# Half of a radial network moved from the count stage into the second edge pass of a two-layer graph network

**Profiler page.** The page is one execution under the profiler, slowest core; times in us unless marked ns, Lnnn a source line. Parts: engine busy times, 40 slices in busy tenths (PEclk is TensorE's granted clock), DMA queues, the critical chain, the costliest instruction groups (busy, mean ns, idle before and its releaser), DMA issues.

```text
span 2210.8 us, 54241 instructions
## 1 busy us (share of the span) xinstructions
PE 1766.3 (80%) x14326; PEld 1427.8 (65%) x14326; DVE 1787.6 (81%) x7877; ACT 1524.3 (69%) x3485; POOL 1185.5 (54%) x1159
## 2 busy tenths in 40 slices
PE   5979999999999888889857787759997777777100
PEld 3657777777777667667656666648886777777100
DVE  6778888888888777777668888849997999999664
ACT  3767777777777576676756667649996999999100
POOL 2116767666666377777657777754440211112576
PEclk9989999999999999999978999979998999999655
DMA  4686666666666566666546666657775888887785
GB/s 158 242 209 219 218 210 220 212 226 214 222 214 210 162 142 148 147 144 147 114 90 116 120 122 119 113 146 244 246 244 171 289 287 288 289 288 268 255 266 176
DMA packets 209488, 437.47 MB, mean 198 GB/s; under 512 B 51948, under 2 KB 90377, under 8 KB 209418
## 3 DMA queue, kind: packets, MB, share of 16 engines
q1 hardware_dynamic: 136730, 361.16, 47.2%
q0 software_dynamic: 59584, 74.91, 18.2%
q10 hardware_dynamic: 13104, 0.61, 0.7%
HBM read 220.08 MB, written 219.00 MB: 199 GB/s over the span
## 4 chain that ended last, share of the span: by engine, by line
PE 42%; issue 15%; ACT 13%; POOL 12%; DMA 8%; DVE 6%; SPq 1%; ACTq 0%; DVEq 0%; POOLq 0%
PE bank L792 17%; ACT hb L1063 7%; PE bank L772 6%; POOL x_tab L513 4%; POOL big L502 4%; PE bank L788 3%; DMA big<-x_tab,idx 3%; PE bank L751 2%; POOL msg_tab L513 2%; ACT ht L1212 2%; PE bank L914 2%; PE bank L924 2%; DMA x_tab<-addb,sidx 2%; DMA out_dram<-hb,final_idx 2%; POOL out_dram L570 2%
## 5 line engine op out<-in xcount | busy, mean ns | idle before, releaser
L1319 DVE BATCH_NORM_STATS2 st<-big 128x6 f32<-128x256 f32 x882 | 315.1, 412 | 117.5 <-DMA big<-x_tab,idx 75.7
L792 PE MATMUL bank<-w_sb,ht 128*128 128x256 f32 x1568 | 391.7, 393 | 0.0
L792 PEld LDWEIGHTS bank<-w_sb,ht 128*128 128x128 f32 x1568 | 282.4, 190 | 75.3 <-issue 44.7
L772 PE MATMUL bank<-ident,hb 128*128 128x128 f32 x1568 | 211.0, 278 | 89.5 <-ACT hb L1063 74.9
L502 POOL DMA_INDIRECT big<-x_tab,idx x196 | 193.0, 985 | 137.3 <-ACT h L1063 61.8
L772 PEld LDWEIGHTS bank<-ident,hb 128*128 128x128 f32 x1568 | 177.7, 142 | 118.8 <-issue 83.5
L557 POOL TENSOR_TENSOR big<-big,bias 128x256 f32<-128x256 f32 x98 | 71.6, 731 | 323.1 <-ACT hb L1063 283.4
L481 POOL DMA_INDIRECT node_edge<-node_tab,idx x196 | 188.3, 961 | 67.5 <-issue 59.0
L1024 ACT ACTIVATE hb<-big,rs 128x256 f32<-128x256 f32 x392 | 207.5, 590 | 19.6 <-DVE rs L1342 16.8
L1063 ACT ACTIVATE hb<-big,rs 128x256 f32<-128x256 f32 x392 | 213.2, 591 | 1.4 <-DVE rs L1342 1.4
L513 POOL DMA_INDIRECT x_tab<-addb,sidx x98 | 156.1, 1593 | 87.1 <-ACT addb L1069 57.7
(11 more groups left out here) (241 smaller groups left out, 4518.3 us busy)
## 6 DMA issues: line engine op xcount, KB each, us to landing
big<-in_x_dram SPq DMA_DIRECT2D x97, 512.0 KB, 3.8
x_tab<-x1b SPq DMA_DIRECT2D x97, 512.0 KB
big<-x_tab SPq DMA_DIRECT2D x97, 512.0 KB, 3.8
out_dram<-x1b SPq DMA_DIRECT2D x97, 512.0 KB, 2.9
x_odd<-x1b SPq DMA_DIRECT2D x48, 512.0 KB
big<-x_odd SPq DMA_DIRECT2D x48, 512.0 KB, 3.8
msg_tab<-zeros SPq DMA_DIRECT2D x50, 256.0 KB, 2.2
tpw_tab<-tpb SPq DMA_DIRECT2D x49, 256.0 KB, 2.0
```

The source lines that it names most:

```text
L772: last = nc.tensor.transpose(bank[q][:, (2 * j + k) * P:(2 * j + k + 1) * P], hb[:, s.slot(2, 2), 2 * q + j, k * P:(k + 1) * P], ident[:])
L792: last = mm(y, ht[:, q, (2 * j + k) * P:(2 * j + k + 1) * P], w_sb[:, k, :], start=False, stop=(j == 1 and k == 1))
L1319: last = v.bn_stats(st[:, k, j, :], row)
```

**Starting point.**

| What | Value |
|---|---|
| median of 3 runs | 2211.45 us |
| lowest, highest | 2210.95, 2212.75 us |
| the profiled execution, its own time | 2212.84 us |
| its span in the trace | 2210.8 us |
| busy: PE, DVE, ACT, POOL | 1766.3, 1787.6, 1524.3, 1185.5 us |
| loads of ScalarE's tables in the whole span | 3, of 1283 ns each |
| second edge pass: first scatter of two steps in a row | at 1272.55 and 1279.10 us |
| the same steps' idle time of POOL before an indirect transfer | 0.30 to 0.46 us |

**Computes.**

```python
h = relu(layernorm(x)); x = x + L0(src, dst, h)      # degree-normalised message passing
h = relu(layernorm(x)); x = x + L1(h, edges, ...)
# in L1:
up0, up1 = h0 @ W_up0, h1 @ W_up1
r = silu(edge_rbf @ M1)          # (E,16) @ (16,64)
r = silu(r @ M2)                 # (64,64)
r = silu(r @ M3)                 # (64,64)
tpw = (r @ M4).reshape(-1, 4, C) # (64,256)
m0e = tpw[:,0]*x0*sh0 + tpw[:,3]*einsum(x1, sh1)*inv3
m1e = tpw[:,1]*x0*sh1 + tpw[:,2]*x1*sh0
msg = segment_sum(m0e / m1e, receiver)
# then linear maps, a polynomial of the messages, a self connection and a norm over all nodes
```

**Change tried.** In the count stage the radial network runs for even pairs only, and only their weights go to and come from the table in memory. The network of odd pairs runs in the second edge pass, on TensorE and ScalarE between that pass's own work, and its weights go straight into the second slot of `tpb`. ScalarE copies the 32 radial columns of a pair (GpSimd did), and the first layer uses 32 rows. In the second edge pass the products that spread the indices use one bank and stand later in TensorE's step. The comparisons of the low digits of both columns and both ends are one operation on VectorE in place of four.

```diff
--- before.py
+++ after.py
...
@@ -69,9 +70,9 @@
         return self.b * (self.unroll // m) + (self.u - d) // m + 1
 
 
-def run(eng, n, skew, body, first=2, unroll=4):
-
-    hi = n // unroll - (1 if n % unroll == 0 else 0)
+def run(eng, n, skew, body, first=2, unroll=4, ahead=0):
+
+    hi = (n - ahead) // unroll - (1 if (n - ahead) % unroll == 0 else 0)
     for s in range(first * unroll):
         body(Step(s // unroll, s % unroll, s, n, unroll))
     with eng.Fori(first, hi, 1) as b:
...
@@ -443,20 +447,6 @@
                 const(g.memset(t, 1.0))
             const(g.memset(eps_col[:], EPS))
             n_consts.append(n[0])
-
-
-            def rbf_step(s):
-                if s.live():
-                    if s.k == 0:
-                        pool.wait_ge(pre["consts"].sem, n_consts[1])
-                        pool.wait_ge(pre["edges"].sem, EDGES_LOADED)
-                    done(pool, cnt["turned0"], s, 2)
-                    settle(pool)
-                    g.tensor_copy(rbf[:, s.slot(0, 2), :, 0:R],
-                                  ea16_sb[:, bass.ds(s.at() * (2 * R), 2 * R)].rearrange("p (a r) -> p a r", a=2)
-                                  ).then_inc(cnt["rbf"].sem, 1)
-
-            run(pool, S, 0, rbf_step)
 
 
             def pace(n):
@@ -594,10 +584,11 @@
             m = msg_tab[0:EDGES, :].rearrange("(p t) d -> p (t d)", t=T)
 
             def tpw_step(s):
-                if s.live(4):
-                    done(sp, cnt["weights"], s, 4)
-                    sp.dma_start(tpw_tab[s.at(4)], tpb[:, s.slot(4, 2)].rearrange("p a k c -> p (a k c)")
-                                 ).then_inc(tpw_out[s.slot(4, 2)].sem, 16)
+                if s.live(4) and s.even(4):
+                    sp.wait_ge(cnt["weights"].sem, s.half(4) + 1)
+                    slot = (s.u - 4) // 2 % 2
+                    sp.dma_start(tpw_tab[s.half(4)], tpb[:, slot].rearrange("p a k c -> p (a k c)")
+                                 ).then_inc(tpw_out[slot].sem, 16)
                 if s.live():
                     n = 2 * D
                     sp.dma_start(m[:, bass.ds(s.at() * n, n)], zeros[:, 0:n]).then_inc(pre["cleared"].sem, 16)
@@ -632,12 +623,12 @@
             run(sp, S, 0, odd_step)
 
 
-            all_landed(sp, tpw_out, S)
+            all_landed(sp, tpw_out, EVEN)
             def tp_step(s):
-                if s.live():
+                if s.live() and s.even(0):
                     done(sp, e2["message"], s, 2)
-                    sp.dma_start(tpb[:, s.slot(0, 2)].rearrange("p a k c -> p (a k c)"),
-                                 tpw_tab[s.at()]).then_inc(tp_in[s.slot(0, 2)].sem, 16)
+                    sp.dma_start(tpb[:, 0].rearrange("p a k c -> p (a k c)"), tpw_tab[s.half(0)]
+                                 ).then_inc(tp_in[0].sem, 16)
 
             run(sp, S, 0, tp_step)
@@ -702,8 +693,26 @@
             mm = nc.tensor.matmul
 
 
-            layers = ((cnt["turned0"], bank[2]), (cnt["layer1"], bank[3]), (cnt["layer2"], bank[6]),
-                      (cnt["layer3"], bank[7]))
+            def mlp_product(s, d, layer, banks, first):
+
+                i = s.half(d) + first
+                free = "weights" if layer == 4 else f"act{layer}"
+                if layer > 0:
+                    pe.wait_ge(cnt[f"act{layer - 1}"].sem, i + 1)
+                if first or s.live(d + 2):
+                    pe.wait_ge(cnt[free].sem, i)
+                if layer == 0:
+                    pe.wait_ge(cnt["rbf"].sem, i + 1)
+                    nc.tensor.transpose(banks[0][0:2 * R, :], rbf[:], ident[:]).then_inc(cnt["turned0"].sem, 1)
+                elif layer < 4:
+                    rows = 2 * R if layer == 1 else P
+                    mm(banks[layer], m_sb[0:rows, layer - 1, :], mlp_t[0:rows, layer - 1, :], start=True, stop=True
+                       ).then_inc(cnt[f"layer{layer}"].sem, 1)
+                else:
+                    for a in range(2):
+                        half = slice(a * C, (a + 1) * C)
+                        last = mm(banks[4 + a], mlp_t[half, 3, :], m4_sb[half, :], start=True, stop=True)
+                    last.then_inc(cnt["layer4"].sem, 1)
 
             def count_step(s):
                 if s.k == 0:
@@ -718,23 +727,9 @@
                             last = mm(bank[which][:, 0:G * J], o[:, 0:P], o[:, P:P + G * J],
                                       start=(s.k == 0 and i == 0), stop=(s.k == S - 1 and i == 1))
                     last.then_inc(cnt["counted"].sem, 1)
-                    done(pe, cnt["rbf"], s, 0)
-                    done(pe, cnt["act0"], s, 1)
-                    nc.tensor.transpose(bank[2][:, 0:P], rbf[:, a].rearrange("p a r -> p (a r)"), ident[:]
-                                        ).then_inc(cnt["turned0"].sem, 1)
-                for i in range(3):
-                    if s.live(i + 1):
-                        done(pe, cnt[f"act{i}"], s, i + 1)
-                        done(pe, cnt[f"act{i + 1}"], s, i + 2)
-                        mm(layers[i + 1][1][:, 0:P], m_sb[:, i, :], mlp_t[:, i, :], start=True, stop=True
-                           ).then_inc(cnt[f"layer{i + 1}"].sem, 1)
-                if s.live(4):
-                    done(pe, cnt["act3"], s, 4)
-                    done(pe, cnt["weights"], s, 5)
-                    for i in range(2):
-                        half = slice(i * C, (i + 1) * C)
-                        last = mm(bank[4 + i][:, 0:D], mlp_t[half, 3, :], m4_sb[half, :], start=True, stop=True)
-                    last.then_inc(cnt["layer4"].sem, 1)
+                for layer in range(5):
+                    if s.live(layer) and s.even(layer):
+                        mlp_product(s, layer, layer, mlp_early, 0)
 
             run(pe, S, 4, count_step)
...
@@ -795,12 +790,12 @@
 
             run_groups(pe, 5, p1_step)
 
-            def spread_own(sm, s):
+            def spread_own(sm, s, banks=2):
 
                 done(pe, sm["own"], s, 0)
                 done(pe, sm["eq"], s, 2)
                 for i in range(2):
-                    last = mm(spread[s.slot(0, 2)][:, i * P:(i + 1) * P], 
+                    last = mm(spread[s.slot(0, 2) if banks == 2 else 1][:, i * P:(i + 1) * P],
                               own[:, s.slot(0, 2), i:i + 1].to_broadcast([P, P]), ident[:],
                               start=True, stop=True)
                 last.then_inc(sm["others"].sem, 1)
@@ -852,13 +847,19 @@
             run(pe, S, 4, e1_step)
 
 
+            def late_mlp(s):
+
+                for layer in range(5):
+                    if s.live(layer - 2) and not s.even(layer - 2):
+                        if layer % 2:
+                            pe.wait_ge(cnt["weights"].sem, EVEN + s.half(layer - 2) + (layer - 3) // 2)
+                        mlp_product(s, layer - 2, layer, mlp_late, EVEN)
+
             def e2_step(s):
                 if s.live(2):
                     done(pe, e2["relu"], s, 2)
                     done(pe, e2["ht"], s, 3)
                     turn(h2[:, s.slot(2, 2), :, 1:ROW], bank[0], e2["turned"])
-                if s.live():
-                    spread_own(e2, s)
                 if s.live(4):
                     done(pe, e2["message"], s, 4)
                     done(pe, e2["eq"], s, 4)
@@ -873,6 +874,11 @@
                                       ht[:, 0, (2 * i + k) * P:(2 * i + k + 1) * P], up_w[:, k, :], start=True,
                                       stop=True)
                     last.then_inc(e2["up"].sem, 1)
+                if s.live():
+                    done(pe, e2["differences"], s, 1)
+                    spread_own(e2, s, 1)
+                late_mlp(s)
+                if s.live(2):
                     done(pe, e2["weighted"], s, 2)
                     settle(pe)
                     for i in range(2):
...
@@ -975,24 +983,41 @@
                 act.dma_start(to, what).then_inc(pre["mlp"].sem, 16)
 
 
+            def mlp_act(s, d, layer, banks, first, slot):
+
+                i = s.half(d) + first
+                if layer < 4 and (first or s.live(d + 2)):
+                    act.wait_ge(cnt[f"layer{layer + 1}"].sem, i)
+                if layer == 0:
+                    act.wait_ge(cnt["turned0"].sem, i + 1)
+                    nc.scalar.copy(mlp_t[0:2 * R, 0, :], banks[0][0:2 * R, :]).then_inc(cnt["act0"].sem, 1)
+                    return
+                act.wait_ge(cnt[f"layer{layer}"].sem, i + 1)
+                if layer < 4:
+                    s_act(mlp_t[:, layer, :], banks[layer], ACT.Silu).then_inc(cnt[f"act{layer}"].sem, 1)
+                else:
+                    for a in range(2):
+                        last = nc.scalar.copy(tpb[:, slot, a].rearrange("p k c -> p (k c)"), banks[4 + a])
+                    last.then_inc(cnt["weights"].sem, 1)
+
+            def take_rbf(s, d, first):
+
+                i = s.half(d) + first
+                if first or s.live(d + 2):
+                    act.wait_ge(cnt["turned0"].sem, i)
```

(96 more changed lines are left out.)

**Estimate beforehand.** The prediction took VectorE to bound the count stage and ScalarE, filled by table loads, the second edge pass in GpSimd's place. From 2211 us, minus 28 and plus 91, it summed to 2274 us and gave 2272 us, between 2245 and 2305.

**Effect.** The kernel now needs 3.2% more time.

The changed kernel took 2283.62 us (median, 2281.89 to 2286.04) against 2212.76 us for the kernel before in the same runs: a ratio of 1.0321, 95% interval 1.0310 to 1.0333. It is 3.2% slower. The profiled execution took 2284.94 us, its span is 2283.1 us.

What follows compares the result with a forecast made beforehand.

Steps and rivals of the forecast that it cites:

- The direction and the mechanism: Second edge pass: Sqrt and Silu in different tables, two loads a step, 2.57 us on ScalarE; kernel slower, chance 0.83.
- The size of a step: Second edge pass: a step was to take about 8.4 us in place of 6.55 us.
- 8.0 us of ScalarE's own time: Second edge pass, each step: 4.36 us present work, 1.0 copies and Silus, 2.57 table loads, 0.1 more.
- 0.9 us of waiting for VectorE in every second step: Second edge pass: ScalarE waits some 0.9 us for VectorE, which itself waited for the late weights.
- TensorE's extra 0.75 us: Second edge pass: the late network's added TensorE work a step, said to fit in GpSimd's step of 6.55 us.
- The loss in the pass: Second edge pass: 49 steps each 1.85 us longer, 91 us lost.
- The gain in the count stage: Count stage: about 1.6 us a step, held by VectorE and its handshake; 49 x 0.58 = 28 us saved.
- The time forecast: Whole kernel: 2272 us, between 2245 and 2305 us.
- the prediction's own sum: Whole kernel: 2211 - 28 + 91 = 2274 us.
- The strongest way to the other side: Second edge pass: Sqrt's table also holds Silu, no loads, GpSimd's pace stays, kernel near 2183 us; faster given 0.15.

**Why the prediction was right, and where it was wrong.**

The main cause of the measured 3.2% is the loading of ScalarE's tables. The moved layers put Silus into a loop that has a Sqrt in every step, and the two functions lie in different tables. The second edge pass then carries 98 loads of 1283 ns more, in the middle of ScalarE's row. With Relu in place of the late Silus, all other instructions and waits kept, the kernel took 2197.1 us, 0.9% less than the kernel before (2216.5 us on that chip), and the pass 350.1 us in place of 441.3 us.

- **The direction and the mechanism held.** The prediction read it from the trace of before: the only Sqrt that follows Silus had a load of 1.28 us ahead of it, and the layers' parity puts a Silu into every step. The trace after has 49 loads ahead of the Sqrt and 50 ahead of a Silu (one of these in the count stage). "ScalarE: Activation LUTs" of the Trainium skill has the rule in its section on table sets, to batch activations by set and not by function; this case agrees, at 91 us.
- **The size of a step, forecast 8.4 us, was 8.41 us in the mean of 370 us, but its terms were off.** The prediction had 8.0 us of ScalarE's own time, and 0.9 us of waiting for VectorE in every second step, because VectorE itself waits for the late weights. ScalarE's own time was 7.79 us. VectorE did wait for the weights, 84.1 us in 22 steps, but ScalarE waited for VectorE's scale only 7.4 us in 22 steps, 0.34 us each, and 0.5 us in all for the variances: the load ahead of the Sqrt lies where that wait would have been. The rest of ScalarE's 0.62 us of idle time a step is mostly for TensorE's products (8.0 us for the transposes, 5.1 us for the late layers, in 44 steps). That the two errors of some tenths cancelled was luck.
- **The prediction had no term for TensorE's clock.** It let TensorE's extra 0.75 us fit, and so they do as long as the clock stays up: without the loads the granted clock in the pass was 0.98 and GpSimd kept its pace, 6.59 us a step against 6.58 us before. With the loads TensorE waits for the full ScalarE (2.81 us in one step), its granted clock behind such a wait was 0.50, the lower level, in a window of 4.8 us, and ScalarE then waits for TensorE. Of two steps with the same work one took 7.55 us with ScalarE never waiting and one 8.93 us, with 1.28 us of ScalarE waiting for products at the lower clock. The 8.0 + 5.1 = 13.1 us of such waits in 44 steps give an estimate of at most about 13 us for this detour inside the 91 us; no run measured it alone.
- **The loss in the pass was forecast as 49 x 1.85 = 91 us and was 97.8 us**, but differently made up. From the first gather to the first scatter the pass took 39.0 us in place of 24.2 us, 14.8 us more, where the prediction had nothing. With Relu in the late layers it took 30.6 us, so 6.4 us of this are the late networks that start there, and 8.4 us come with the loads. From the first scatter on the pass lost 402.3 - 319.3 = 83.0 us, 1.73 us for each of 48 steps and not 1.85 us, as the last four steps, with hardly any late work left, took only 6.4 to 7.0 us.
- **The gain in the count stage, forecast as 28 us, was 27.3 us** (the load behind its last copy moved from 136.94 to 109.68 us), but that was luck too. The prediction let VectorE hold the stage at 1.6 us a step and priced TensorE at 1.43 us. The stage ran at 1.74 us a step, and VectorE waited for TensorE. Halving the network took 0.44 us from TensorE's step of 2.18 us and not 0.75 us, which is 21 us in 48 steps. Most of the rest came from two places outside the forecast: TensorE and ScalarE stood for a store of the weights early in the stage before, 2.7 us, and hardly did after; and the network's last layers took 10.0 us behind the last count products before and 6.6 us after. With the low digits compared in four operations again the load behind the stage started at 109.71 us and the kernel took 2283.9 us, so the joined comparison gave none of it.
- **The time forecast, 2272 us, is 11.6 us short of the measured 2283.6 us.** 6.8 us of that are the pass, 2 us lie between the prediction's own sum, 2274 us, and the figure that it gave, 1.8 us in the kernel before, which took 2212.8 us and not 2211 us, and 0.7 us in the count stage.
- **The costs of loads and moved work don't add.** The loads alone (one tiny Silu a step in the kernel before) cost the kernel 35.3 us and the pass 36.0 us, the moved work alone cost the pass 6.6 us, and together they cost it 97.8 us. ScalarE had 6.55 - 4.36 = 2.19 us a step to spare, and either addition could use them, but only once; and only with both did TensorE's granted clock fall to 0.84 in the pass, from 0.91 before.
- **The strongest way to the other side was the right one to name**: without loads the prediction had the kernel at 2183 us, from a start of 2211 us, 1.3% faster; with Relu in place of the late Silus, and so without the loads, it was 0.9% faster.

**What to carry to other kernels.**

Before activations are moved into a loop, list the functions of that loop by table, in the order of the steps: here two functions of different tables in one step cost two loads of 1.28 us in each step, even where the second function was one instruction of 0.20 us. The room of an engine has to be read in time per step with everything that the move brings, and is spent only once. An engine that fills up can also slow the one that waits for it: here TensorE's granted clock in the pass went from 0.91 to 0.84, and some steps grew by 1.4 us. And when a stage's pace shows in one engine's row, as the 1.74 us of the count stage in TensorE's, fewer instructions on an engine that waits for it gain nothing, and a pace is read over more than one pair of steps.
